# Both weight rows from one two-row product series, stacked routing weights, and a reordered opening

### What does this kernel compute?

```python
patches = x.reshape(b, C, h, P, w, P).transpose(0, 2, 4, 3, 5, 1).reshape(b, h * w, P * P * C)
z = layernorm(patches, ln1_g, ln1_b)                     # 768 values
z = layernorm(einsum('bnp,pe->bne', z, W_proj) + b_proj, ln2_g, ln2_b)
h = concatenate([concatenate([cls, z], 1) + pos_emb, txt], 1)   # 16 x 114 x 256
h = h + attention(layernorm(h))                          # 16 heads, causal, keys and values by latents of 128
x = layernorm(h)
inh = sigmoid(x @ Wr / temperature)                      # 8 experts
weights = ...                                            # from the distance of inh to 1/e, top 2 as fallback
e_out = einsum('beti,eid->betd', silu(gate(x)) * up(x), Wd)
return h + einsum('bte,betd->btd', weights, e_out)
```

### What was edited?

One series of six products with the two columns (gain and shift of ln1) as stationary operand makes both sums as two rows; ScalarE copies them to SBUF, and one product each with a column of the unit matrix spreads a row over 108 rows. The copies of `unit` and `causal` on ScalarE move behind the first tile's work. The patch loads, statistics and scalings are reordered, one of the first tile's stores is issued by ScalarE, and the first pair's keys are copied half by ScalarE, half by VectorE. In the router the high and low part of Wr stand side by side in one stationary tile, so a chunk takes four products instead of six; the two parts of the logits are added after their transposition, and the temperature is applied in the exponential. The transposition of the second routing weights moves behind the first half of the gate and up products of step 7.

```diff
-        wrh = sb(ctx, "wrh", [128, KT, 128], F32R)
-        wrl = sb(ctx, "wrl", [128, KT, 128], F32R)
+        wrs = sb(ctx, "wrs", [128, KT, 128], F32R)
+        wrh, wrl = wrs[:, :, 0:NE], wrs[:, :, NE:2 * NE]
...
-            for t in range(1, 4):
-                patches_in(t)
-            sp.dma_start(raw[:, :], attn_weights).then_inc(attw_in, 16)
+            patches_in(1)
+            patches_in(2)
             for i in range(TILE):
                 sp.dma_start(pos[i * NPATCH:(i + 1) * NPATCH, :], pos_emb[0, 1:, :]).then_inc(pos_in, 16)
+            patches_in(3)
+            sp.dma_start(raw[:, :], attn_weights).then_inc(attw_in, 16)
...
-            scales(0)
             pool.wait_ge(rows_in, 16)
...
             embeddings(0)
+            scales(0)
             pool.wait_ge(attw3_hi, 3)
+            pool.wait_ge(z_ready, 2)
             pool.tensor_tensor(attw_l[:, 0:2 * C], raw[:, 0:2 * C], attw_h[:, 0:2 * C].bitcast(F32),
...
+            act.wait_ge(mean_ready, 1)
+            act.activation(pn[:, :], praw[:, 0, :], ACT.Identity, bias=offset[0:TW, 0:1]).then_inc(pn_ready, 1)
+            patches_out(0)
+            act.wait_ge(column_in, 16)
+            act.wait_ge(wproj_in, 16)
+            for k in range(PT):
+                act.activation(wg[:, k, :], wproj[:, k, :], ACT.Identity, scale=column[:, k:k + 1]).then_inc(wg_ready, 1)
+            act.wait_ge(sums_ps, 1)
+            act.copy(sums[:, :], psY[0:2, 0:C]).then_inc(sums_ready, 1)
             act.wait_ge(ident_ready, 4)
             act.wait_ge(unit_set, 2)
             for i in range(NB):
...
+            act.wait_ge(crow_ps, 1)
+            act.copy(crow[:, :], proj_b[0:TW, 0:C]).then_inc(crow_ready, 1)
+            embeddings_normalised(0)
             act.wait_ge(attw_in, 16)
             act.copy(attw_h[:, 0:2 * C], raw[:, 0:2 * C]).then_inc(attw3_hi, 1)
...
+            act.wait_ge(emb_ready, 1)
+            act.dma_start(h[1:1 + NPATCH, 1:2, :], emb[0][NPATCH:2 * NPATCH, :].unsqueeze(1)).then_inc(emb_put[0], 16)
...
                 if g == 0:
                     act.wait_ge(halves_set, 2)
+                    for a in range(2):
+                        act.activation(head_keys[0][:, a, 0, :], proj_b[:, 0:TG], ACT.Identity,
+                                       scale=halves[:, a:a + 1]).then_inc(first_keys, 1)
+                    return
...
             patch_moments(1)
-            patch_moments(2)
-            seeds(0)
             dve.wait_ge(brow_ps, 1)
             dve.wait_ge(rows_in, 16)
-            step.then(dve.tensor_tensor(brow[:, :], psY[0:TW, 0:C], rows[:, 0, :], ALU.add))
+            step.then(dve.tensor_tensor(brow[:, :], proj_a[0:TW, 0:C], rows[:, 0, :], ALU.add))
             embedded(0)
             embedding_moments(0)
             norm_chain(Z_COL[0], Z_COL[0] + 1)
             dve.sem_inc(ln2_ready, 1)
+            patch_moments(2)
+            seeds(0)
             patch_moments(3)
...
             embedding_moments(2)
+            low_latents(0)
             tokens_in(1)
             token_moments(3, 6)
             seeds(3)
-            low_latents(0)
             embedded(3)
             queries_out(0)
+            dve.wait_ge(halves_set, 2)
+            dve.wait_ge(qk_ps, 2)
+            for a in range(2):
+                dve.tensor_scalar(head_keys[0][:, a, 1, :], trans[:, TG:2 * TG], halves[:, a:a + 1], None,
+                                  ALU.mult).then_inc(first_keys, 1)
+            embedded(4)
             embedding_moments(3)
-            embedded(4)
-            patch_moments(5)
-            seeds(4)
             dve.wait_ge(tiles_set, 4 + BLOCKS - 1)
             maximum(0)
             maxima_out(0)
...
             low_latents(1)
+            patch_moments(5)
+            seeds(4)
             maxima_out(1)
...
-            def weight_row(ps, first, done):
+            def weight_sums():
 
                 pe.wait_ge(column_in, 16)
                 pe.wait_ge(wproj_in, 16)
+                both = column[:, 0:2 * PT].rearrange("p (a k) -> p a k", a=2)
                 for k in range(PT):
-                    last = pe.matmul(ps[0:TW, 0:C], column[:, first + k:first + k + 1].to_broadcast([128, TW]), wproj[:, k, :],
-                                     start=(k == 0), stop=(k == PT - 1))
-                last.then_inc(done, 1)
+                    last = pe.matmul(psY[0:2, 0:C], both[:, :, k], wproj[:, k, :], start=(k == 0), stop=(k == PT - 1))
+                last.then_inc(sums_ps, 1)
+
+            def weight_row(ps, a, done):
+
+                pe.wait_ge(sums_ready, 1)
+                pe.matmul(ps[0:TW, 0:C], ident[0:2, a:a + 1].to_broadcast([2, TW]), sums[:, :],
+                          start=True, stop=True).then_inc(done, 1)
...
             patch_transposes(0)
-            weight_row(psY, PT, brow_ps)
+            weight_sums()
             embed(0)
+            weight_row(proj_a, 1, brow_ps)
+            weight_row(proj_b, 0, crow_ps)
             patch_transposes(1)
-            weight_row(proj_b, 0, crow_ps)
             embed(1)
...
                 for k in range(KT):
-                    last = three_pass(pe, proj_b[:, 0:TC], wrh[:, k, :], wrl[:, k, :], x2_chunk(x2h, k, c), x2_chunk(x2l, k, c),
-                                      k == 0, k == KT - 1)
+                    pe.matmul(proj_b[:, 0:TC], wrs[:, k, :], x2_chunk(x2h, k, c), start=(k == 0), stop=False)
+                    last = pe.matmul(proj_b[:, 0:TC], wrs[:, k, :], x2_chunk(x2l, k, c), start=False, stop=(k == KT - 1))
...
                     last.then_inc(gu_ps, 1)
+                    if n == 7 and m == 0:
+                        weights_back(1)
...
-                if n == 6:
-                    weights_back(1)
                 if n == 14:
                     weights_back(2)
```

More of the change, by code:

```diff
@@ L138, in build @@
         wr_raw = sb(ctx, "wr_raw", [128, KT, NE])
-        wrh = sb(ctx, "wrh", [128, KT, 128], F32R)
-        wrl = sb(ctx, "wrl", [128, KT, 128], F32R)
+        wrs = sb(ctx, "wrs", [128, KT, 128], F32R)
+        wrh, wrl = wrs[:, :, 0:NE], wrs[:, :, NE:2 * NE]
         temp = sb(ctx, "temp", [128, 2])
         power = sb(ctx, "power", [128, 1])
-        lgT = sb(ctx, "lgT", [NE, TC])
+        lgT = sb(ctx, "lgT", [2 * NE, TC])
         rt = sb(ctx, "rt", [T, 10, NI * NE])
@@ L188, in build @@
         halves = sb(upto_attention, "halves", [128, 2])
+        sums = sb(upto_attention, "sums", [2, C])
         keys = sb(upto_attention, "keys", [128, T], F32R)
@@ L231, in build @@
         pos_in = sem("pos_in")
+        sums_ps = sem("sums_ps")
+        sums_ready = sem("sums_ready")
         crow_ps = sem("crow_ps")
@@ L280, in build @@
         keys_ready = sem("keys_ready")
+        first_keys = sem("first_keys")
         queries_ready = sem("queries_ready")
@@ L486, in tokens_put @@
                 for m, i in enumerate(images(t)):
+                    if i == 1:
+                        continue
                     sp.dma_start(h[1:1 + NPATCH, i:i + 1, :],
@@ L549, in _ @@
             pool.memset(mv[:, :, :], 1.0).then_inc(mv_set, 1)
-            pool.memset(wrh[:, :, :].bitcast(F32), 0.0).then_inc(wr_cleared, 1)
-            pool.memset(wrl[:, :, :].bitcast(F32), 0.0).then_inc(wr_cleared, 1)
+            pool.memset(wrs[:, :, :].bitcast(F32), 0.0).then_inc(wr_cleared, 1)
             pool.memset(ident[:, :], 1.0).then_inc(ones_set, 1)
@@ L701, in _ @@
                 act.copy(causal_t[strip(i), :], triangle[1][strip(i), strip(i)]).then_inc(unit_set, 1)
[L702 to L708, removed]
             patches_out(1)
@@ L715, in _ @@
                 act.copy(by_strips(attw_h, AQ, a), in_order(raw_uqT, a)).then_inc(attw3_hi, 1)
-            act.wait_ge(crow_ps, 1)
-            act.copy(crow[:, :], proj_b[0:TW, 0:C]).then_inc(crow_ready, 1)
-            embeddings_normalised(0)
             patches_out(2)
+            act.wait_ge(emb_ready, 1)
+            act.dma_start(h[1:1 + NPATCH, 1:2, :], emb[0][NPATCH:2 * NPATCH, :].unsqueeze(1)).then_inc(emb_put[0], 16)
             act.wait_ge(aT_ps, 1)
@@ L791, in logits_out @@
                 after(act, lg_ps, c)
-                act.copy(lgT[:, :], proj_b[0:NE, 0:TC]).then_inc(lgT_ready, 1)
+                act.copy(lgT[:, :], proj_b[0:2 * NE, 0:TC]).then_inc(lgT_ready, 1)
             def inhibition_exp(r):
@@ L796, in inhibition_exp @@
                 at = ROUTED_ROWS[r]
-                act.activation(rt[:, 1, at], rt[:, 0, at], ACT.Exp, scale=-1.0).then_inc(route_exp, 1)
+                act.activation(rt[:, 1, at], rt[:, 0, at], ACT.Exp, scale=temp[0:T, 1:2]).then_inc(route_exp, 1)
             def distance_exps(r):
@@ L825, in _ @@
             act.wait_ge(wr_in, 32)
-            act.wait_ge(wr_cleared, 2)
-            act.copy(wrh[:, :, 0:NE], wr_raw[:, :, :]).then_inc(wrh_ready, 1)
+            act.wait_ge(wr_cleared, 1)
+            act.copy(wrh, wr_raw[:, :, :]).then_inc(wrh_ready, 1)
             for n in range(1, NI):
@@ L1137, in logits @@
```

(36 more changed lines are left out.)

### What did one profiled run look like?

The page is one execution under the profiler, slowest core; times in us unless marked ns, Lnnn a source line. Parts: engine busy times, 40 slices in busy tenths (PEclk is TensorE's granted clock), DMA queues, the critical chain, the costliest instruction groups (busy, mean ns, idle before and its releaser), DMA issues.

```text
span 420.2 us, 9071 instructions
## 1 busy us (share of the span) xinstructions
PE 386.6 (92%) x3612; PEld 336.4 (80%) x3612; DVE 249.5 (59%) x534; ACT 186.4 (44%) x318; POOL 154.4 (37%) x218
## 2 busy tenths in 40 slices
PE   2997988899998779999989999999999999999993
PEld 1776766787787667989978899989999999999982
DVE  4688767778767883568783354664444444444351
ACT  5534446657856555457522274323322233232230
POOL 3272215465254413656353132323324233332330
PEclk9999999999999999999999999999999999999998
DMA  7841000020221122231202021102221112021001
GB/s 201 220 127 61 12 3 16 14 76 3 78 76 38 43 78 47 46 97 44 101 0 47 22 64 49 32 17 46 46 67 24 44 22 46 22 68 45 23 2 44
DMA packets 14210, 22.21 MB, mean 53 GB/s; under 512 B 1887, under 2 KB 12331, under 8 KB 14040
## 3 DMA queue, kind: packets, MB, share of 16 engines
q1 hardware_dynamic: 14168, 21.63, 18.9%
HBM read 19.09 MB, written 1.93 MB: 50 GB/s over the span
## 4 chain that ended last, share of the span: by engine, by line
PE 72%; DVE 13%; ACT 7%; issue 4%; POOL 2%; POOLq 0%; DVEq 0%; ACTq 0%
PE ring L91 12%; PE ring L92 12%; PE ring L93 12%; PE proj_a L91 4%; PE proj_a L93 4%; PE proj_a L92 4%; ACT probs L772 3%; PE trans L91 3%; DVE mx L1083 3%; PE trans L92 3%; PE trans L93 3%; PE ring L1559 2%; PE psY L1572 2%; PE ring L1529 2%; DVE stats L945 1%
## 5 line engine op out<-in xcount | busy, mean ns | idle before, releaser
L662 POOL TENSOR_TENSOR hf<-sg,wu 128x456 f32<-128x456 f32 x64 | 74.6, 1172 | 145.1 <-DVE wu L1305 105.2
L91 PE MATMUL ring<-x2h,expert_w_hi 128*128 128x456 f32 x252 | 93.0, 369 | 0.4 <-DVE wu L1305 0.4
L92 PE MATMUL ring<-x2h,expert_w_lo 128*128 128x456 f32 x252 | 92.9, 368 | 0.0
L93 PE MATMUL ring<-x2l,expert_w_hi 128*128 128x456 f32 x252 | 92.3, 366 | 0.0
L1305 DVE TENSOR_TENSOR wu<-ring,wb 128x456 f32<-128x456 f32 x63 | 39.3, 631 | 79.1 <-PE ring L93 74.4
L888 ACT ACTIVATE sg<-ring 128x456 f32<-128x456 f32 x63 | 34.5, 551 | 107.5 <-PE ring L93 107.5
L1312 DVE TENSOR_TENSOR hl<-hf,hh 128x456 fp32r<-128x456 f32 x64 | 54.3, 853 | 25.5 <-ACT hh L895 23.2
L895 ACT CAST hh<-hf 128x456 fp32r<-128x456 f32 x64 | 36.2, 572 | 36.6 <-POOL hf L662 36.6
L91 PEld LDWEIGHTS ring<-x2h,expert_w_hi 128*128 128x128 f32 x252 | 47.3, 188 | 5.3 <-issue 0.5
L93 PEld LDWEIGHTS ring<-x2l,expert_w_hi 128*128 128x128 f32 x252 | 47.2, 187 | 4.8
L92 PEld LDWEIGHTS ring<-x2h,expert_w_lo 128*128 128x128 f32 x252 | 47.3, 188 | 4.4
(11 more groups left out here) (252 smaller groups left out, 693.8 us busy)
## 6 DMA issues: line engine op xcount, KB each, us to landing
wb<-routing_rows SPq DMA_DIRECT2D x32, 228.0 KB, 3.1
stage<-in_expert_weights SPq DMA_DIRECT2D x8, 768.0 KB, 4.3
out_tokens<-res SPq DMA_DIRECT2D x8, 228.0 KB
praw<-in_patches SPq DMA_DIRECT2D x5, 324.0 KB
h<-in_txt SPq DMA_DIRECT2D x2, 616.0 KB
raw<-in_attn_weights SPq DMA_DIRECT2D x1, 1024.0 KB, 14.1
wproj<-in_W_proj SPq DMA_DIRECT2D x1, 768.0 KB, 7.3
h<-emb SPq DMA_DIRECT2D x16, 36.0 KB
```

Of the source, the lines that this page charges most:

```text
L91: pe.matmul(out, whi, xhi, start=first, stop=False)
L92: pe.matmul(out, wlo, xhi, start=False, stop=False)
L93: return pe.matmul(out, whi, xlo, start=False, stop=last)
L662: pool.tensor_tensor(hf[m][:, :], sg[m][:, :], wu[m][:, :], ALU.mult).then_inc(hf_ready, 1)
```

### How long did it take before?

| | |
|---|---|
| median of 3 runs | 422.77 us |
| the profiled execution | 421.92 us, span 420.2 us |
| TensorE busy | 386.6 us (92%) |
| VectorE busy | 249.5 us (59%) |
| ScalarE busy | 186.4 us (44%) |
| GpSimd busy | 154.4 us (37%) |
| granted TensorE clock, mean | 0.997 |

### Did it help?

New time over old: 1.0155, so slower.

The kernel became slower: 429.29 us (426.52 to 431.85, 4 runs) against 422.67 us (422.52 to 423.39, 4 runs), a ratio of 1.0155 with an interval of 1.0126 to 1.0184. The profiled execution took 431.85 us, its span is 430.0 us instead of 420.2. TensorE's busy time grew from 386.6 to 392.5 us although it has fewer products, and the mean granted clock fell from 0.997 to 0.978. The profiled execution is the slowest of four: the others took 430.43, 428.15 and 426.52 us at mean clocks of 0.978, 0.986 and 0.986, so its profile shows the upper end of the loss.

What follows compares the result with a forecast made beforehand. It took TensorE as the bound from about 180 us, chains through all engines before, and mainly VectorE's program order up to the first maximum. Gains 0.3 + 0.8 + 1.6 + 1.0 = 3.7 us from 422.77 gave 419.0 us, range 416.8 to 421.0.

Steps and rivals of the forecast that it cites:

- First tile earlier: Opening: ScalarE's copies of unit and causal leave the first patch tile's way; pn starts near 6.8, about 0.8 us earlier.
- the one series: Weight rows in the opening: two series (3.65 us for the first) become one of about 3 us, plus copy and two products.
- gain of 0.4 us: First tile's embedding: only 0.4 us gained, as brow's row comes behind it; 0.3 us counted at the first attention tile.
- The scaling on GpSimd: Opening: scales(0) behind embeddings(0); tile 1's shift starts near 24 us instead of 22.15, without its 2.25 us stretch.
- Around the first maximum: Around 41 us: patch tile 5's statistics leave the way, half the first key copies go to VectorE; 0.8 us gained.
- Routing: Router: eight of 24 products go, at 0.2 us each, for 1.6 us gained.
- the moved transposition: Second routing weights: transposition behind half a product hides its 1.0 us wait, if that wait is the second's.
- strongest opposite case: First two images: late scales(0) and statistics before maxima_out(1) cost 3 us each, giving 425 us; slower overall given 0.04.

### Why was the prediction wrong?

The forecast was 419.0 us, faster by 3.7 us; the kernel took 429.29 us, slower by 6.6 us.

**The main cause.** The change leaves TensorE idle at three places before 48 us, products behind these breaks run at half pace, and one engine's new order delays the first keys, so that a delay of 3.3 us at the first attention tile becomes 9.3 us at the first exponential. Shown by mending three things in the changed kernel: with ten transpositions filling the break ahead of the sums and the two weight rows made as before it took 424.74 us, and with VectorE's order around the first latents put back too, 422.71 us, 1.0000 of the kernel before (0.9974 to 1.0026). Between 20 and 62 us the profile of the change has 13.7 us at the 1.2 GHz level; that of before has none, and that last kernel 3.4 us. Even that kernel isn't faster than the one before: of the forecast gain of 3.7 us nothing is left.

**First tile earlier: the mechanism was turned round.** The step said that moving ScalarE's copies of unit and causal away makes the first tile 0.8 us earlier, and that this is a gain. The tile came 2.1 us earlier, as the activation table was loaded at 0.78 us. It brought nothing, because W_proj lands at 9.7 us and both the gain-folded weights and the sums need it. Before, the transpositions ran into the sums without a break (8.60 to 13.4 us). Now TensorE sits idle for 1.95 us, and the twelve records take 5.20 us, 0.43 us each, where the second series of the kernel before took 0.23. Undoing the weight rows alone left the series at 5.17 us; ten transpositions in the break brought that series to 3.48. The granted-clock column shows 1.00 for this opening, so the level there is read from the pace: in the stretch with 0.50 six records of the same 256 columns took 2.77 us, 0.46 each. The Trainium skill, in "TensorE: Matmul & The Clock Gate", section "What's actually happening", says that the lower of the two levels is the default and activity releases the throttle; the traces agree, as the same series takes 5.17 us behind a break and 3.48 without one. The Trainium skill warns in the same text, section "Seeing it yourself", that the recorded clock events are not always to be trusted, and 0.43 us a record at a shown 1.00 agrees.

**Two columns are no cheaper, and the row came late.** The step took about 3 us for the one series, and counted the spreading products behind the first embedding only as a gain of 0.4 us at the first tile's embedding `z` instead of a larger one. Behind the break the width of the stationary operand made no difference: with the pair repeated to 108 columns the sums took 5.35 us, with two columns 5.20. Without a break two columns took 4.28 us (the new rows alone, put into the kernel before) and 4.31 us (the change with ten transpositions in the break), and 108 columns took 3.65 us in the kernel before and 2.88 to 3.48 us in the three kernels with the break filled and the rows made as before. So there two columns look dearer; no run changed the width alone there. And the row for brow now ends behind the embedding and a hand-over to ScalarE: undoing the rows alone brought the first `z` from 18.83 to 17.59 us, and the rows alone, put into the kernel before, cost 1.3 us (424.06 us). The forecast gain of 0.4 us at `z` was a loss of 2.7.

**The scaling on GpSimd was seen, but sized from the wrong start.** That the row `shift` of the second patch tile would wait for GpSimd, and lose its 2.25 us stretch, came true: 0.48 us, behind a wait of 1.05. The Trainium skill's "GPSIMD Engine Reference", section "Specifications", lists the SBUF interfaces as shared with VectorE; the trace agrees, the shift took 2.25 us while GpSimd ran its additions and subtractions and 0.48 with GpSimd's subtraction held back behind it. But it started at 26.92 us, not near 24, as it follows `z`. With the break filled and the rows as before, `z` 0.16 us earlier than in the kernel before still gave a first attention tile 0.42 us later. So the work between the two, with its new order of scalings and statistics, takes about 0.6 us longer; which part of that order does it isn't shown.

**Around the first maximum: the wrong neighbour.** The step counted 0.8 us, for the statistics of patch tile 5 leaving the way and the key copies shared by two engines; no run shows that gain by itself. It passed over another line of the same diff: VectorE now waits for the first latents and takes the statistics of tokens 3 to 5 behind them, where before it took them during that wait. So its half of the keys comes late, TensorE waits 2.15 us for it, and the clock falls. That one order back, in the kernel with the break filled and the rows as before, moved the first exponential from 54.76 to 51.62 us, 2.6 us of it behind the first attention tile, and the time from 424.74 to 422.71 us. Filling TensorE's wait with four products instead moved it to 53.91, 1.1 us counted from that tile, and the time to 423.79 us. Both profiles have 3.4 us at half clock between 20 and 62 us, so the late keys and the clock both have a part.

**The clock was left out of the sum.** The forecast treated idle time of TensorE as free. Six products in the 3.25 us wait ahead of the first attention tile, which make nothing earlier, kept the clock at 1.00 from 36 to 42 us and moved the first exponential 3.9 us forward. The time with them was 427.71 us (1.0113 of the kernel before, 1.0081 to 1.0144); that is not clear of noise against the change's 1.0155 (1.0126 to 1.0184).

**Routing: the size was about right, the hiding was not.** Eight products less were to give 1.6 us, the moved transposition 1.0. From the first exponential to the end the kernel before takes 369.3 us (420.2 less 50.87). Where the clock stayed up in the experts, as in the change with the sums made 108 columns wide, that part took 368.4 us (426.6 less 58.22): a gain of about 1.0 of the 2.6. The transposition's wait could not be hidden, because the products put ahead of it wait for VectorE work that stands behind the same routing operations: 1.00 and 0.37 us before became one wait of 2.13 us. Without these 0.8 us more of waiting the gain would be about 1.8 us, an estimate from these numbers, near the 1.6 counted for the products. In the profile of the change the clock fell behind that wait (0.86 in 222 to 234 us), and the part took 369.8 us.

**The warning named the wrong way.** The strongest opposite case, 425 us, put the loss on the late scaling and the moved patch statistics. The time was slower than that case, by idle TensorE, its clock and the late keys; the work between the first `z` and the first attention tile, with the late scaling in it, took only about 0.6 us longer.

### What carries over to other kernels?

Before moving work to an engine's front, ask what lands last there: an earlier first step ahead of the same transfer only tears a hole into TensorE's work, and the hole can cost more than its length. Read the granted clock beside the waits of a start, and count products behind a longer wait at half pace as the bad case of a forecast. When one engine's program is reordered, look for work that used to fill a wait; moving the wait ahead of it pushes it all back.

### What did the runs show of the hardware?

The fall of the clock does not need a wait as long as the 3.25 us one. At the first scores it came behind waits of 2.08 to 2.15 us in all six profiles that have one there, and not behind those of 1.14 and 1.42 us. In the experts it came behind waits of 2.07 to 2.13 us in five of eight profiles; in the change with the sums made 108 columns wide the wait was 2.14 us and the fall absent. The length of the wait alone doesn't tell, though. Ahead of the first attention tile the clock fell behind waits of 1.67 and 1.89 us, and in two of three profiles with 2.02 to 2.04 us. And from 20 us on it fell for over 3 us behind a wait of only 0.79 us in two kernels (the new rows alone, and the change with ten transpositions in the break), but not in the change itself, which has the same wait. The time of one kernel goes with the clock: the change with its weight rows made as before took 422.95 and 424.36 us at mean clocks of 0.992 and 0.993, and 426.3 to 427.9 at 0.986. What filled a break could be work of any use or none: ten transpositions whose results are thrown away brought the series behind them from 5.17 to 3.48 us.
